# A graph network kernel on one core: two layers of the last chunk issued behind the last aggregation matmul

### What does this kernel compute?

```python
def conv(x, a, eps, W, b):              # N = 4096, D = 128, L = 3
    ax = a @ x                          # a is 4096 x 4096
    h = ax + (1.0 + eps[0]) * ax
    for i in range(L):
        h = relu(h @ W[i].T + b[i])
    return h

out1 = conv(x, adj, eps1, W1, b1)       # branch 0
out2 = conv(x2, adj, eps2, W2, b2)      # branch 1
merged = concatenate((out1, out2), axis=1)
out = layernorm(x + merged @ Wm.T + bm)
```

### What does the change do?

In the last chunk's tail, the aggregation of the right half is no longer cut by branch 0's third layer and the left half's second layer. Both are issued behind the right half's last aggregation matmul. The right half's first layer is issued ahead of the left half's third layer, where it stood behind it. The orders of ScalarE and VectorE are changed in the same way. No instruction is added or removed.

```diff
 # ScalarE
             split_agg(LAST, *left)
             relu(LAST, *br0, 1)
             relu(LAST, *left, 0)
+            split_agg(LAST, *right)
             relu(LAST, *br0, 2)
             relu(LAST, *left, 1)
-            split_agg(LAST, *right)
+            relu(LAST, *right, 0)
             relu(LAST, *left, 2)
-            relu(LAST, *right, 0)
             relu(LAST, *right, 1)
             relu(LAST, *right, 2)
 # VectorE
             split_agg(LAST, *left)
             split_layer(LAST, *br0, 1)
             split_layer(LAST, *left, 0)
+            split_agg(LAST, *right)
             split_layer(LAST, *br0, 2)
             split_layer(LAST, *left, 1)
-            split_agg(LAST, *right)
+            split_layer(LAST, *right, 0)
             split_layer(LAST, *left, 2)
-            split_layer(LAST, *right, 0)
             split_layer(LAST, *right, 1)
 # TensorE
             run_layer(LAST, *br0, 1)
             multiply(*right, tail[:2])
             run_layer(LAST, *left, 0)
-            multiply(*right, tail[2:4])
+            multiply(*right, tail[2:]).then_inc(agg1_last_done[1], 1)
             run_layer(LAST, *br0, 2)
-            multiply(*right, tail[4:6])
             run_layer(LAST, *left, 1)
-            multiply(*right, tail[6:]).then_inc(agg1_last_done[1], 1)
+            run_layer(LAST, *right, 0)
             run_layer(LAST, *left, 2)
-            run_layer(LAST, *right, 0)

             pe.wait_ge(y_ready, LAST)
             merge(LAST, slice(0, 1), (BR0, BR1), done=False)
             run_layer(LAST, *right, 1)
```

### What did one profiled run look like?

How to read it: one execution, slowest core, us unless ns; L and a number is a source line. 1 busy time by engine, 2 the same in 40 slices (tenths; PEclk the granted TensorE clock), 3 DMA queues, 4 the chain that set the end, 5 groups by cost and what they waited for, 6 DMA issues and landing times.

```text
span 416.7 us, 5520 instructions
## 1 busy us (share of the span) xinstructions
PE 405.4 (97%) x1922; PEld 337.8 (81%) x1922; DVE 240.3 (58%) x339; ACT 209.5 (50%) x276; POOL 28.4 (7%) x27
## 2 busy tenths in 40 slices
PE   7999999999999999999999999999999999999992
PEld 3888888888888888888888888888888888898981
DVE  2886574952659255690666807484275934568134
ACT  4775575623575146730667208562367514672262
POOL 0000100010000300021000200003000040002000
PEclk9999999999999999999999999999999999999996
DMA  7999965570747617384355815558065660800000
GB/s 238 377 389 377 382 235 177 200 280 1 254 150 253 200 47 255 119 308 127 102 200 189 299 66 188 173 188 303 4 236 167 244 209 28 265 13 27 25 2 26
DMA packets 25260, 76.27 MB, mean 183 GB/s; under 512 B 3168, under 2 KB 7648, under 8 KB 25248
## 3 DMA queue, kind: packets, MB, share of 16 engines
q1 hardware_dynamic: 24048, 72.17, 50.1%
q0 software_dynamic: 1200, 3.93, 2.4%
HBM read 73.99 MB, written 2.10 MB: 183 GB/s over the span
## 4 chain that ended last, share of the span: by engine, by line
PE 95%; DMA 1%; ACT 1%; DVE 1%; SPq 1%; issue 0%
PE agg L454 25%; PE agg L456 25%; PE agg L455 25%; PE agg L466 3%; PE agg L471 3%; PE agg L476 3%; PE layer L503 3%; PE layer L500 3%; PE layer L501 2%; PE merged L515 2%; DMA adj_raw<-adj_tiles 1%; PE merged L517 1%; SPq L176 0%; ACT h_hi L267 0%; DVE h_lo L348 0%
## 5 line engine op out<-in xcount | busy, mean ns | idle before, releaser
L454 PE MATMUL agg<-adj_hi,x_hi 128*128 128x512 f32 (+1 forms) x488 | 183.5, 376 | 0.0
L456 PE MATMUL agg<-adj_hi,x_lo 128*128 128x512 f32 (+1 forms) x488 | 183.3, 376 | 0.0
L455 PE MATMUL agg<-adj_lo,x_hi 128*128 128x512 f32 (+1 forms) x488 | 183.2, 375 | 0.0
L333 DVE TENSOR_TENSOR adj_lo<-adj_raw,adj_hi 128x1024 fp32r<-128x1024 f32 x128 | 150.7, 1222 | 17.4 <-ACT adj_hi L238 16.5
L238 ACT ACTIVATE adj_hi<-adj_raw 128x1024 fp32r<-128x1024 f32 (+1 forms) x128 | 127.3, 1058 | 12.3 <-DMA adj_raw<-adj_tiles 9.2
L454 PEld LDWEIGHTS agg<-adj_hi,x_hi 128*128 128x128 f32 x488 | 91.8, 188 | 16.9
L455 PEld LDWEIGHTS agg<-adj_lo,x_hi 128*128 128x128 f32 x488 | 91.8, 188 | 16.9
L456 PEld LDWEIGHTS agg<-adj_hi,x_lo 128*128 128x128 f32 x488 | 91.8, 188 | 16.8
L348 DVE TENSOR_TENSOR h_lo<-h,h_hi 128x512 fp32r<-128x512 f32 (+1 forms) x51 | 33.7, 661 | 62.3 <-ACT h L269 62.3
L340 DVE SCALAR_TENSOR_TENSOR h_lo<-agg,scale,h_hi 128x512 fp32r<-128x512 f32 (+1 forms) x17 | 12.2, 720 | 83.2 <-ACT h_hi L261 83.2
L267 ACT ACTIVATE h_hi<-layer,bias 128x512 fp32r<-128x512 f32 (+1 forms) x48 | 32.3, 672 | 53.4 <-PE layer L503 53.4
(11 more groups left out here) (41 smaller groups left out, 190.1 us busy)
## 6 DMA issues: line engine op xcount, KB each, us to landing
adj_raw<-adj_tiles SPq DMA_DIRECT2D x127, 512.0 KB, 4.6
x_raw<-x SPq DMA_DIRECT2D x32, 128.0 KB, 5.5
resid<-x POOLq DMA_DIRECT2D x8, 256.0 KB, 5.2
out<-normed POOLq DMA_DIRECT2D x7, 256.0 KB, 4.5
adj_raw<-adj_tiles SPq DMA_DIRECT2D x2, 256.0 KB, 2.9
w_raw<-w_in_out SPq DMA_DIRECT2D x1, 512.0 KB, 7.6
out<-normed SPq DMA_DIRECT2D x2, 128.0 KB, 2.3
bm_rows<-bm SPq DMA_DIRECT2D x1, 64.0 KB, 6.2
```

Source lines behind the costliest of these rows:

```text
L333: nc.vector.tensor_tensor(adj_lo[:, u % RING, :], adj_raw[:, u % RING, :], adj_hi[:, u % RING, :].bitcast(F32), ALU.subtract).then_inc(adj ...
L454: nc.tensor.matmul(agg[s][:, at], xh, ah, start=kt == 0, stop=False)
L455: nc.tensor.matmul(agg[s][:, at], xh, al, start=False, stop=False)
L456: mm = nc.tensor.matmul(agg[s][:, at], xl, ah, start=False, stop=kt == KT - 1)
```

### How fast was the old version?

| | us |
|---|---|
| median of 3 runs | 419.59 |
| lowest, highest | 418.23, 420.71 |
| span of the profiled execution | 416.7 |
| TensorE busy | 405.4 (97% of the span) |
| VectorE busy | 240.3 (58%) |
| ScalarE busy | 209.5 (50%) |

### Faster or slower?

Slower: a run takes 0.55% more time than it did.

The changed kernel takes 421.19 us in the median of 20 runs (419.94 to 423.12), beside 419.13 us for the kernel before (20 runs, 417.63 to 420.71). The ratio is 1.0055, with a 95% interval of 1.0042 to 1.0067: 0.55% slower, or 2.3 us of 419.13.

What follows compares the result with a forecast made beforehand. TensorE was taken as the limit up to the last aggregation matmul, then a hand-over chain among ScalarE, VectorE and TensorE. The 1.7 us delay added to 419.59 gave 421.3 us, range 420.1 to 422.7.

Steps and rivals of the forecast that it cites:

- The earlier last aggregation brings nothing: Behind the last aggregation matmul, which starts about 1.1 us earlier: that gain ends on ScalarE, where two ReLU pairs now follow.
- The forecast's own way to a faster kernel: If the left half's third layer keeps off the first merged tile's path, the earlier last aggregation counts in full: 418.6 us.
- The left half's chain: Left half's second ReLU at 403.77, third matmul of layer 3 at 405.12, its ReLU at 405.55, difference ready at 406.90.
- The tile holds back the right half's second layer by 1.7 us: In TensorE's order this layer stands behind the first merged tile; its third matmul comes at 407.5 against 405.79.
- From there the chain to the store is unchanged: From the third matmul of the right half's second layer to the store nothing changes, so all 1.7 us reaches the end.
- a clock that falls before the last matmul: After the longer thin stretch on TensorE, such a clock fall would add up to about 1 us to the time.
- Within 0.5%: Chance that the whole kernel's time changes by no more than 0.5%: 0.52, beside 0.44 for slower and 0.04 for faster.

### Why was the prediction right, and which step fell short?

The main cause of the measured slowdown is a wait that the new order makes. On TensorE the first merged tile of the last chunk stands ahead of the right half's second layer, and it needs the left half's third difference. The change sends the ReLU pairs of branch 0's third and the left half's second layer to ScalarE after the last aggregation, and the left half's third layer behind the right half's first. In the changed kernel the tile could start only at 407.45 us, and the layer behind it, whose operands were there at about 406.4, started at 407.74. The right half's second ReLU came 5.02 us after the point where both kernels have done the same TensorE work (the common point), against 3.45 before: 1.57 us. With nothing but the tile issued behind that layer, this fell to 3.51 us and the time to 420.04 us, beside 419.33 for the kernel before on the same chip (ratio 1.0022 instead of 1.0055). The second cause is TensorE's clock, which fell ahead of the last matmuls and cost 0.83 us in the profiled execution: the part behind the right half's second ReLU took 7.38 us instead of 6.55, and 6.55 again with nothing but matmuls on zeros put into TensorE's waits, while the part ahead stayed at 5.02. With the tile behind the layer and matmuls on zeros in TensorE's waits, which kept the clock up, the ratio was 1.0002 (0.9992 to 1.0012). Such matmuls in the kernel before gave 0.9987, so beside that kernel 0.15% is left, hardly more than the noise.

- **The earlier last aggregation brings nothing: right.** The forecast was that the 1.1 us won there end on ScalarE, whose queue got longer. The right half's first layer did start where the left half's third had been (403.33, with 0.56 us of scatter from ahead of the change, against 402.77). Its ReLU came at 405.04 against 404.44, so net of the scatter it gained nothing: ScalarE was busy with the two other pairs from 403.17 on. The forecast's own way to a faster kernel (418.6 us, if the left half's third layer kept off the tile's path) was closed for the same reason: with the tile out of the way the right half's second ReLU still came 3.51 us after the common point, not ahead of the 3.45 of the kernel before.
- **The left half's chain: right.** Its second ReLU was forecast at 403.77 and its third at 405.55. They came at 404.33 and 406.10, which is 403.77 and 405.54 without the scatter. Putting branch 0's third layer back in its old place took 0.7 us off the end of this chain, putting the left half's second layer back took 0.7 us off it too, and the ratios were 1.0026 and 1.0031. Both layers share the loss.
- **The tile holds back the right half's second layer by 1.7 us: right.** The third matmul of that layer was forecast at 407.5 and came at 408.03, 407.47 without the scatter, against 405.79 before. The Trainium skill, page "PSUM — Partial Sum Buffer", section "Engine vs sequencer instructions", says that matmuls start and complete in program order. By that rule the layer waits behind the tile, and the trace agrees: its operands were written by ScalarE from 405.04 on and by VectorE from 405.93 to about 406.4, and it started at 407.74.
- **"From there the chain to the store is unchanged": wrong, the term that was left out of the sum.** The forecast named a clock that falls before the last matmul only as a possible addition of up to about 1 us, worked out from no row, and left it out of the sum. In the profiled execution it did fall, near 408.7 us, where before it fell near 410.2, with the last matmul already issued. The part behind the right half's second ReLU took 7.38 us instead of 6.55. So the sum should have been 1.6 + 0.8 = 2.4 us instead of 1.7; the measured ratio is 2.3 us. That 421.3 lies so near the 421.19 us is partly luck: it was counted from a median of 419.59, from three runs, where twenty gave 419.13, and this start, 0.46 us too high, made up for most of the missing term. "Within 0.5%" was called a little likelier than slower by more, and 0.55% came out (0.42 to 0.67).
- **What the clock costs in the timed runs is known less well.** Matmuls on zeros in TensorE's waits kept the clock at 1.00 and brought the ratio from 1.0055 to 1.0025, 1.3 us. The kernel before with such matmuls was at 0.9987 (0.9973 to 1.0001), so part of the 1.3 us, about half a microsecond, is likely no loss of the change. The granted clocks bear this out: of 47 executions of the kernel before, on two chips, 25 had a mean of 0.990 or less and took about 0.9 us more than the 18 at 0.992 or more, while the changed kernel had 0.988 or less in all 20. What is left is near the 0.83 us of the trace.

### What carries over to other kernels?

Behind its last large block of matmuls a kernel like this one is a few chains of hand-overs on queues that run in order, so a move is to be followed on each queue, not only on the chain that it is meant to shorten. Ask of each instruction that stands ahead of the critical one what it waits for: here TensorE stood idle for 1.2 us ahead of a tile of the other half, while the layer behind the tile was ready for most of that time. A stretch that becomes thinner on TensorE can lose its clock earlier, and what then still has to run goes into the sum.

### What did the runs show of the hardware?

- The granted clock is at one of two levels here, 1.00 (2.4 GHz) and 0.50 (1.2 GHz). In the changed kernel it fell in a stretch where TensorE was busy 1.39 of 2.70 us, and its longest wait behind the last aggregation was 1.21 us. A wait of 1.75 us that ended at 10.97 us left it at 1.00 (10 to 12 us), and in the kernel before, busy 1.35 of 2.70 us in the same stretch (406.3 to 409 us), it was still at 1.00. The first matmul of the last merged tiles reads 0.39 us at the high level (kernel before) and 0.58 us at the low one (changed kernel). The Trainium skill, page "TensorE: Matmul & The Clock Gate", Part 1, says that the default state is throttled and that activity releases the throttle. By that rule matmuls in the waits help to keep the clock, and the traces agree: with matmuls on zeros in the waits it was 1.00 from 409 to 411 us instead of 0.50.
- The moment at which it falls isn't a property of the order alone. It was 408.7 us in the changed kernel and near 407.9 with the left half's second layer put back between the aggregation matmuls (0.50 from 408 to 411 us). With branch 0's third layer put back in that way it was 412.5, when the last matmul had gone (1.00 from 409 to 411 us), though both of these have nearly the same length up to the right half's second ReLU (4.31 and 4.28 us). It also moves between executions of one kernel: the mean granted clock of the kernel before ran from 0.986 to 0.994 in 47 executions. The 25 at 0.990 or less took about 0.9 us longer than the 18 at 0.992 or more.
- Matmuls on zeros placed in waits cost the path nothing that the traces show: with them in the changed kernel's waits the right half's second ReLU came 5.02 us after the common point, as without them, and the rest took 6.55 us, as in the kernel before.
